# A four-layer graph network on one core: gathers of each destination's newest row spread over three stretches, the constants loaded by two queues, and the edge sums one step earlier

## The chip, the core and the metric

The kernel runs on one core of a Trainium2 chip. The metric is the time of one execution on the device in microseconds (us). A core has TensorE (matmuls, PE in the profile; its weight loads are PEld), VectorE (DVE), ScalarE (ACT), GpSimd (POOL) and SyncE (SP). Each works through its own list of instructions in order, and they meet only at semaphores. A DMA is issued by an instruction of one of the queues (SP's, ACT's or POOL's) and raises a semaphore when it lands.

## What is computed

Four graph layers follow each other, each with a residual and a layer norm around it. There are 50,000 nodes and 12,500 edges of 128 features, float32, with the edges sorted by destination `dst`.

```python
xn = layernorm(x, g1, b1)                                    # layer 0
h = (1 + eps_gin) * xn + segment_sum(relu(xn[src] + edge_attr), dst)
x1 = x + relu(h @ Wg1 + bg1) @ Wg2 + bg2
x = ln(x + x1 + gelu(layernorm(x1, g2, b2) @ Wf1 + bf1) @ Wf2 + bf2)
x = ln(x + (1 + eps) * x + segment_sum(x[dst], src))         # layer 1
h = ((1 + eps) * x + segment_sum(x[src], dst)) @ W1.T + b1   # layer 2, batch norm over nodes
x = ln(x + x + relu(relu(bn(h)) @ W2.T + b2))
q, k, v = x @ Wq + bq, x @ Wk + bk, x @ Wv + bv              # layer 3: softmax over each dst's edges
x = ln(x + segment_sum(alpha * v[src], dst) + x @ Wskip + bskip)
```

## The kernel before

Nodes go in 98 groups of 512 rows (`NG`), the sorted edges in 25 groups of 512 (`EG`), each group in 4 tiles of 128 rows (`R`). Beside the node rows, every edge carries a row of its own, the newest value of its destination, so a node that receives edges is computed in its last edge's row. The table `newest` says where the newest row of a node stands. `map_scatter` fills it; gathers of one number per edge from it give `news_i` (for each `src`) and `newd_i` (for each `dst`). There are 100 of each, one per tile of edges; `newd_i` is first needed late in the second pipeline.

The stages in order:

- **Start.** SP issues 32 DMAs of constants (`const_dmas`, line 436), then writes and reads back three index tables, and loads the first x rows. DVE waits for all constants, then for the tables, and makes the index tiles. POOL waits for both.
- **First pipeline** (`step`, layer 0), 98 node steps and 25 edge steps, the latter in steps 103 to 127 by the group that leaves. In each step DVE makes variances, POOL takes them to the power -0.5 in two instructions ("the root", line 609), and DVE multiplies. In the same step POOL issues gathers, and in the edge part four scatters that add the sums of layer 1 into a table in memory ("the put", line 691; a put waits for the landing of the one before it). The sums of a group are made by a matmul of X with a mask of equal `src` (`q.add`), are copied by ACT into one of two buffers (`sums2`), and then are put (`q.put`).
- **Beats** (layer 1's norm, batch-norm sums of layer 2).
- **Second pipeline** (`step2`, layer 2), 25 edge groups, then 98 node groups, one root per two steps. A step issues two gathers of `newd_i` until step 49.
- **Layer 3** (`l3_step`), 25 edge groups. POOL gathers each group's source rows (`l3_gather`), takes a root, and scatters the output rows. The first six groups, 24 gathers, are issued ahead of the first step.

Of the kernel before, what the change touches and what calls it, by code (L numbers as in the profile page):

```python
# [23 lines left out]
P = 128  # L24
# [23 lines left out]
GATHERED = 6  # L48
STEPS3 = EG + 3
UNITS = 2 * EG  # L50
K2 = EG + NG
STEPS2 = K2 + 12
BATCHES2 = K2 // 2 + 4
# [73 lines left out]
class Step:  # L127


    def __init__(self, s):  # L130
# [9 lines left out]
        self.add = s - 6 - NG if 0 <= s - 6 - NG < EG else None  # L140
        self.put = s - 7 - NG if 0 <= s - 7 - NG < EG else None
# [21 lines left out]
def build(nc, a):  # L163
    ctx = ExitStack()
    with ctx:
# [87 lines left out]
        sums_at = sb("sums_at", [P, 2, R], I32)  # L253
# [8 lines left out]
        sums2 = [w["h"][:], w["xh1"][:]]  # L262
# [84 lines left out]

        POOL_CONST, ROWS_READY, SETUP_DVE, TABLES = 13, 14, 22, 16 * 11
# [85 lines left out]
        def _(sp):  # L434
            for dst, src in const_dmas():
                sp.dma_start(dst, src).then_inc(const_loaded, 16)

            sp.wait_ge(pool_const, POOL_CONST)
# [10 lines left out]
            def load(m):  # L449
                ge(sp, xh1_made, m - 2)  # L450
                ge(sp, xb_made, m - 2)
                ge(sp, xc_made, m - 2)
                row = LAST if m == NG - 1 else m * G
                sp.dma_start(xin3[m % 3], rows4(a["x"][row:row + G, :])).then_inc(x_loaded[m % 3], 16)

            load(0)
            load(1)
# [23 lines left out]
            def step(q):  # L481
# [15 lines left out]
                k = q.s - 5 - NG  # L497
# [88 lines left out]
        def _(pool):  # L586
# [47 lines left out]
            def step(q):  # L634
                s = q.s
                if 0 <= s - 1 < NG:
                    m = s - 1
                    pool.wait_ge(x_loaded[m % 3], 16 * (m // 3 + 1))
                    ge(pool, x1_made, m - 1)
                    POOL.tensor_tensor(xb_ring[m % 2], xin3[m % 3], bcast(bg2r), ALU.add).then_inc(xb_made, 1)  # L640

                for ahead in (3, 2):
# [9 lines left out]

                if s < BATCHES:
# [9 lines left out]
                    inverse_root(rn[:, s % 2, 0, 0:q.width], vv[:, 0:q.width]).then_inc(powc, 1)  # L663
                if s < ET // 2:
# [16 lines left out]
                if q.put is not None:  # L681
# [8 lines left out]
                    for r in range(R):  # L690
                        POOL.indirect_dma_start(Y, bass.IndirectOffsetOnAxis(ap=sums_at[:, k % 2, r:r + 1], axis=0),
                                                sums2[k % 2][:, r, :], None, bounds_check=SPARE + G - 1,
                                                compute_op=ALU.add).then_inc(l1_added[k % 2], 16)
# [1058 lines left out]
```

## Time and profile before

| | us |
|---|---|
| median of 3 runs | 2600.87 (2599.42 to 2600.92) |
| profiled execution, its own time | 2598.2 |
| its span, first to last instruction | 2596.5 |
| busy PE, DVE, POOL, ACT | 2196.4, 2136.5, 1967.3, 1803.0 |
| mean granted TensorE clock, share of full speed | 0.927 |

The profile is of one execution. Times count from the span's start. An engine's busy time is a sum over stages that have different limits, so the table names no bound by itself; what a stage waits for is read from its own rows. A row of the timeline gives start, duration, engine, line, operation and tiles, and in brackets how long the engine had stood idle before it and what ended that. "SPq" is SP's queue issuing DMAs.

### The profile page before, as it was taken

The numbers are of one execution on the slowest core, as the hardware profiler recorded it, in microseconds if no ns is written. First come the engines' busy times: TensorE is split into PE (matmuls) and PEld (weight loads), VectorE is DVE, ScalarE is ACT, GpSimd is POOL, SyncE is SP. The second block draws the span as 40 slices with busy tenths as digits, with TensorE's granted clock in tenths as the row PEclk, the third lists the DMA queues.
The fourth block names the chain that finished last, engine by engine and source line by source line (L and its number), as shares of the span: only waits on it lengthen the run. The fifth ranks groups of instructions, "written<-read, shape, count | busy, mean of one in ns | idle before, by whom it ended". The sixth has DMA issues, their size and how long they took to land. (4 is left out here: it accounts for less than half of the span.)

```text
span 2596.5 us, 45332 instructions
## 1 busy us (share of the span) xinstructions
PE 2196.4 (85%) x12335; PEld 1579.7 (61%) x12335; DVE 2136.5 (82%) x7960; ACT 1803.0 (69%) x3724; POOL 1967.3 (76%) x1511
## 2 busy tenths in 40 slices
PE   3999999999999999999971366565899999688884
PEld 1777777777777777777761355442566776444442
DVE  3888888888888888888872599867899999868886
ACT  2888888888888887554531377763599999745453
POOL 5888888878888888477773477858877885478875
PEclk9999999999999999999985688877999999988887
DMA  3444433322222221133337766634556666411110
GB/s 74 101 113 113 124 104 90 94 66 71 63 72 64 71 65 55 36 44 43 48 41 206 212 197 194 203 96 130 171 193 212 223 222 203 146 44 36 40 37 25
DMA packets 289700, 281.77 MB, mean 109 GB/s; under 512 B 52606, under 2 KB 201454, under 8 KB 289449
## 3 DMA queue, kind: packets, MB, share of 16 engines
q1 hardware_dynamic: 246249, 234.17, 28.9%
q0 software_dynamic: 43200, 44.70, 9.5%
q8 instruction: 103, 1.69, 0.3%
q14 instruction: 148, 1.21, 0.2%
HBM read 137.89 MB, written 142.34 MB: 108 GB/s over the span
## 5 line engine op out<-in xcount | busy, mean ns | idle before, releaser
L609 POOL TENSOR_TENSOR rn<-chv,mhalf 128x4 f32<-128x4 f32 (+2 forms) x368 | 734.9, 2005 | 271.2 <-DVE chv L1381 100.7
L835 PEld LDWEIGHTS pm<-Wf,gT 128*128 128x128 f32 x3936 | 468.3, 192 | 57.8 <-issue 57.8
L835 PE MATMUL pm<-Wf,gT 128*128 128x128 f32 x3936 | 479.3, 275 | 0.0
L829 PE MATMUL pm3a<-w_n,Wf 128*128 128x512 f32 x492 | 260.6, 611 | 3.1 <-ACT w_n L1085 2.8
L829 PE MATMUL pm3b<-w_n,Wf 128*128 128x512 f32 x492 | 252.2, 594 | 0.0
L1049 ACT ACTIVATE gT<-pm3a,bf1c 128x512 f32<-128x512 f32 x246 | 167.2, 680 | 90.3 <-PE pm3a L829 90.3
L1049 ACT ACTIVATE gT<-pm3b,bf1c 128x512 f32<-128x512 f32 x246 | 167.9, 683 | 13.9 <-PE pm3b L829 5.6
L1053 ACT ACTIVATE oB<-ub,ynm 128x128 f32<-128x128 f32 x392 | 170.5, 486 | 0.0
L794 PE MATMUL pT<-ident,w_xh 128*128 128x128 f32 x932 | 142.8, 276 | 27.8 <-ACT w_xh L1079 14.4
L829 PEld LDWEIGHTS pm3b<-w_n,Wf 128*128 128x128 f32 x492 | 93.0, 190 | 118.9 <-issue 85.8
L794 PEld LDWEIGHTS pT<-ident,w_xh 128*128 128x128 f32 x932 | 112.4, 143 | 83.8 <-issue 64.4
L1079 ACT ACTIVATE w_xh<-xin,rn 128x128 f32<-128x128 f32 x264 | 108.8, 482 | 66.1 <-DVE rn L1434 59.8
L1085 ACT ACTIVATE w_n<-pT,cols 128x512 f32<-128x512 f32 x123 | 94.3, 767 | 74.0 <-PE pT L794 73.7
L1294 DVE BATCH_NORM_STATS2 st<-ub 128x6 f32<-128x128 f32 x652 | 141.6, 279 | 4.3
L1402 DVE TENSOR_SCALAR w_xh<-w_x,rn 128x128 f32<-128x128 f32 x492 | 137.3, 342 | 4.7 <-DVE rn L1396 0.3
L1294 DVE BATCH_NORM_STATS2 st<-w_x 128x6 f32<-128x128 f32 x616 | 134.2, 281 | 4.5
L612 POOL DMA_INDIRECT gr<-in_x_dram,src_i x100 | 98.8, 988 | 48.1 <-DVE src_i L1288 24.8
L800 PE MATMUL pm<-Wg,w_r 128*128 128x128 f32 x984 | 131.7, 277 | 2.4 <-ACT w_r L1073 2.3
L612 POOL DMA_INDIRECT news_i<-newest,src_i x100 | 110.8, 1108 | 23.9 <-issue 23.7
L1360 DVE TENSOR_TENSOR ub<-pm,s2b 128x512 f32<-128x512 f32 x123 | 84.6, 688 | 50.1 <-PE pm L835 50.0
L800 PEld LDWEIGHTS pm<-Wg,w_r 128*128 128x128 f32 x984 | 120.5, 193 | 6.0 <-ACT w_r L1073 5.9
L630 POOL DMA_INDIRECT newest<-pos_i,skip_or_dst x100 | 102.1, 1021 | 24.4 <-issue 24.4
(340 smaller groups left out, 6153.1 us busy)
## 6 DMA issues: line engine op xcount, KB each, us to landing
table_y<-oB SPq DMA_DIRECT2D x97, 256.0 KB
xin<-in_x_dram SPq DMA_DIRECT2D x66, 256.0 KB
table_c<-oA SPq DMA_DIRECT2D x65, 256.0 KB, 2.5
out_dram<-s2b SPq DMA_DIRECT2D x65, 256.0 KB
table_y<-X SPq DMA_DIRECT2D x51, 256.0 KB, 3.7
gT<-table_y SPq DMA_DIRECT2D x38, 256.0 KB, 4.5
xin<-table_b SPq DMA_DIRECT2D x34, 256.0 KB, 3.0
table_b<-s2b SPq DMA_DIRECT2D x33, 256.0 KB
```

The source lines that it names most:

```text
L609: return POOL.tensor_tensor(out, in_, mhalf[:, 0:in_.shape[-1]], ALU.pow)
L612: POOL.indirect_dma_start(dst, None, table, bass.IndirectOffsetOnAxis(ap=index, axis=0)).then_inc(s, 16)
L630: POOL.indirect_dma_start(newest, bass.IndirectOffsetOnAxis(ap=skip_or_dst[:, t:t + 1], axis=0), pos_i[:, t:t + 1], None, bounds_check=N - ...
L794: mm = pe.transpose(out[:, r * P:(r + 1) * P], src(r), ident[:])
L800: mm = pe.matmul(out[:, r * D:(r + 1) * D], lhs[:, r, :], rhs, start=True, stop=True)
L829: pe.matmul(pm3[c % 2][:], Wf1[:, c * P:(c + 1) * P], f(w["n2"][:]), start=True, stop=True).then_inc(mm3_done, 1)
L835: mm = pe.matmul(pm4[:, r * D:(r + 1) * D], gT[:, c, r * P:(r + 1) * P], Wf2[:, c, :], start=(c == 0 and r == 0), stop=(c == 3), skip_grou ...
L1049: A.activation(gT[:, c, :], pm3[c % 2][:], ACT.Gelu, bias=bf1c[:, c:c + 1]).then_inc(gelu_made, 1)
L1053: return A.activation(oB[:, ou % 2, r, :], ub[:, ou % 2, r, :], ACT.Identity, scale=ynm[:, (s - 1) % 2, 0, r:r + 1], bias=ynm[:, (s - 1) % ...
L1079: last = A.activation(w["xh1"][:, r, :], x[:, r, :], ACT.Identity, scale=rn[:, b, 0, 4 + r:5 + r], bias=rn[:, b, 1, 4 + r:5 + r])
L1294: last = V.bn_stats(to[:, r, :], src(r))
L1402: last = V.tensor_scalar(w["xh2"][:, r, :], w["x1"][:, r, :], rn[:, b, 0, 12 + r:13 + r], rn[:, b, 1, 12 + r:13 + r], ALU.mult, ALU.add)
```

## The change

1. **Start.** ACT issues the first 24 constants, SP the other 8 in two parts around the tables, after the first two loads of x. ACT makes one dummy ACTIVATE early, so its first table load comes then. In step 0 POOL's root comes ahead of the four gathers.
2. **Sums one step earlier.** `add` and `put` have a lag of 5 and 6 in place of 6 and 7. ACT writes the group's X rows ahead of the gelus of the step. The sums and their indices have three buffers in place of two, so a copy waits for a put that is one older.
3. **`newd_i`.** 25 of the 100 gathers go to steps 101 to 125 of the first pipeline, one each, ahead of the root. One each goes to the 25 edge steps of the second, and two each to its next 25 steps.
4. **Layer 3's first gathers.** 6 of the 24 go between and behind the last three roots of the second pipeline.

```diff
@@ Step
-        self.add = s - 6 - NG if 0 <= s - 6 - NG < EG else None
-        self.put = s - 7 - NG if 0 <= s - 7 - NG < EG else None
+        self.add = s - 5 - NG if 0 <= s - 5 - NG < EG else None
+        self.put = s - 6 - NG if 0 <= s - 6 - NG < EG else None
@@ build
-        sums2 = [w["h"][:], w["xh1"][:]]
+        sums3 = [w["h"][:], w["xh1"][:], w["xhs"][:]]
+        BY_ACT = 24                       # EARLY = 6, PLACES1 = 25
@@ SP
-            for dst, src in const_dmas():
-                sp.dma_start(dst, src).then_inc(const_loaded, 16)
+            load(0)
+            load(1)
+            constants(BY_ACT, BY_ACT + 6)
             sp.wait_ge(pool_const, POOL_CONST)
...
-            load(0)
-            load(1)
+            constants(BY_ACT + 6, None)
             sp.wait_ge(tables_written, 16 * 8)
@@ POOL, step
+            def own_place(t):
+                gather(newd_i[:, t:t + 1], newest, dst_i[:, t:t + 1], newd_got)
+                if s > 0:
+                    unit_gathers(s)
+                if 0 <= s - NG - 3 < PLACES1:
+                    own_place(s - NG - 3)
                 if s < BATCHES:
                     pool.wait_ge(var_made, 5 * (s + 1))
...
+                if s == 0:
+                    unit_gathers(s)
@@ POOL, step2
                     inverse_root(rn[:, i % 2, 0, :], vv[:]).then_inc(c_pow, 1)
-                for t in (2 * q.s, 2 * q.s + 1):
+                    if i == BATCHES2 - 3:
+                        for k in range(3):
+                            pool.wait_ge(c_xst[k], XST[k])
+                        pool.wait_ge(c_turned, NG)
+                        pool.wait_ge(c_y, K2)
+                    if i >= BATCHES2 - 3:
+                        for tile in range((0, 3, 5)[i - BATCHES2 + 3], (3, 5, EARLY)[i - BATCHES2 + 3]):
+                            l3_tile(tile)
+                k = PLACES1 + q.s
+                for t in (k,) if q.s < EG else (k + q.s - EG, k + q.s - EG + 1):
                     if t < ET:
-                        gather(newd_i[:, t:t + 1], newest, dst_i[:, t:t + 1], newd_got)
+                        own_place(t)
@@ ACT
+            for dst, src in list(const_dmas())[0:BY_ACT]:
+                act.dma_start(dst, src).then_inc(const_loaded, 16)
+            act.wait_ge(pool_const, POOL_CONST)
+            A.activation(h_sums[:, 0, 0:1], fresh[:], ACT.Identity)
             act.wait_ge(const_loaded, CONST)
...
-                    ge(act, l1_added[k % 2], 16 * R * (k // 2))
-                    A.copy(f(sums2[k % 2]), pT1[:]).then_inc(l1["rows"], 1)
+                    ge(act, l1_added[(k + 1) % 2], 16 * R * ((k - 1) // 2))
+                    A.copy(f(sums3[k % 3]), pT1[:]).then_inc(l1["rows"], 1)
```

Three places show it in POOL's list. The first is the start, where `gr` is the gather of source rows, `rn` the root, `newest` the scatter of `map_scatter` and `oA` an addition. Before:

```order
L612 DMA gr<-in_x_dram,src_i 128x128 x4
L609 TENSOR_TENSOR rn<-chv,mhalf 128x4
L609 TENSOR_TENSOR rn<-chv,mhalf 128x8
L630 DMA newest<-pos_i,skip_or_dst 50000x1 x2
L640 TENSOR_TENSOR oA<-xin,bg2r 128x512
```

and with the change:

```order
L615 TENSOR_TENSOR rn<-chv,mhalf 128x4
L615 TENSOR_TENSOR rn<-chv,mhalf 128x8
L618 DMA gr<-in_x_dram,src_i 128x128 x4
L636 DMA newest<-pos_i,skip_or_dst 50000x1 x2
L661 TENSOR_TENSOR oA<-xin,bg2r 128x512
```

The same instructions stand there; the four gathers went behind the root. The second place is the end of the first pipeline's edge part, where `table_y` is a put of four scatters. Before:

```order
L691 DMA table_y<-w_xh,sums_at 63312x128 x4
L609 TENSOR_TENSOR rn<-chv,mhalf 128x4 x2
L691 DMA table_y<-w_h,sums_at 63312x128 x4
L609 TENSOR_TENSOR rn<-chv,mhalf 128x4 x2
L691 DMA table_y<-w_xh,sums_at 63312x128 x4
L691 DMA table_y<-w_h,sums_at 63312x128 x4
L691 DMA table_y<-w_xh,sums_at 63312x128 x4
L691 DMA table_y<-w_h,sums_at 63312x128 x4
```

and with the change:

```order
L707 DMA table_y<-w_xhs,sums_at 63312x128 x4
L618 DMA newd_i<-newest,dst_i 128x1
L615 TENSOR_TENSOR rn<-chv,mhalf 128x4 x2
L707 DMA table_y<-w_h,sums_at 63312x128 x4
L615 TENSOR_TENSOR rn<-chv,mhalf 128x4 x2
L707 DMA table_y<-w_xh,sums_at 63312x128 x4
L707 DMA table_y<-w_xhs,sums_at 63312x128 x4
L707 DMA table_y<-w_h,sums_at 63312x128 x4
```

One put fewer stands behind the last root, and a `newd_i` gather stands between put and root. The third place is the second pipeline, at its first roots. Before:

```order
L612 DMA newd_i<-newest,dst_i 128x1 x8
L609 TENSOR_TENSOR rn<-chv,mhalf 128x16
L612 DMA newd_i<-newest,dst_i 128x1 x4
L609 TENSOR_TENSOR rn<-chv,mhalf 128x16
L612 DMA newd_i<-newest,dst_i 128x1 x4
```

and with the change, first there, and then at the last roots of that pipeline, where `xin` is a gather for layer 3:

```order
L618 DMA newd_i<-newest,dst_i 128x1 x4
L615 TENSOR_TENSOR rn<-chv,mhalf 128x16
L618 DMA newd_i<-newest,dst_i 128x1 x2
L615 TENSOR_TENSOR rn<-chv,mhalf 128x16
L618 DMA newd_i<-newest,dst_i 128x1 x2
```

```order
L615 TENSOR_TENSOR rn<-chv,mhalf 128x16 x12
L618 DMA xin<-table_c,news_i 128x128 x3
L615 TENSOR_TENSOR rn<-chv,mhalf 128x16
L618 DMA xin<-table_c,news_i 128x128 x2
L615 TENSOR_TENSOR rn<-chv,mhalf 128x16
L618 DMA xin<-table_c,news_i 128x128 x3
```

Between two roots two gathers stand in place of four, for ten pairs of roots; then once three, and then four as before. At the end the roots, which stood in one block, have gathers between them.

## Rows read from the trace of the kernel before

**Rows 1.** Busy times of stretches: length, PE, PEld, DVE, ACT, POOL, PEclk, DMA share, GB/s

```profile
1085.00:1385.00 300.00, 261.58 (x1632) 200.96 (x1631) 233.41 (x954) 135.51 (x241) 213.28 (x144) 0.94 0.31 42
...
1738.00:1772.00 34.00, 24.61 (x50) 10.48 (x50) 21.11 (x86) 13.17 (x19) 26.25 (x21) 0.50 0.23 66
1772.00:1830.00 58.00, 30.25 (x93) 13.90 (x94) 43.55 (x181) 20.57 (x31) 49.69 (x38) 0.79 0.51 148
```

**Rows 2.** Timeline of the start

```profile
0.80 0.87 SPq L436 DMA_DIRECT2D Wg<-in_L_gnn_Wg_dram  x2
...
15.07 0.91 SPq L436 DMA_DIRECT2D eps<-in_L_gnn_eps_dram  x2
...
19.89 0.15 DVE L1258 TENSOR_SCALAR k<-eps 128x1 f32<-128x1 f32 x1 [19.89 <-DMA eps<-in_L_gnn_eps_dram]
...
24.91 0.23 DVE L1270 CAST rows_f<-rows_i 100x128 f32<-100x128 int32 x1 [4.29 <-DMA rows_i<-src_sorted]
...
28.77 1.15 POOL L612 DMA_INDIRECT gr<-in_x_dram,src_i  x1 [24.84 <-DVE src_i L1288]
...
43.11 3.29 POOL L609 TENSOR_TENSOR rn<-chv,mhalf 128x4 f32<-128x4 f32 x2
```

**Rows 3.** Busy times of 8 to 10 us, columns as in rows 1

```profile
8.00:10.00 2.00, 0.00 (x0) 0.00 (x0) 0.00 (x0) 0.00 (x0) 0.00 (x0) 1.00 0.14 1
```

**Rows 4.** Timeline of one edge step with sums, first pipeline

```profile
1154.48 2.52 POOL L609 TENSOR_TENSOR rn<-chv,mhalf 128x4 f32<-128x4 f32 x2 [2.24 <-DVE chv L1381]
...
1160.94 0.69 ACT L1049 ACTIVATE gT<-pm3a,bf1c 128x512 f32<-128x512 f32 x1 [1.93 <-PE pm3a L829]
...
1164.28 1.64 ACT L1124 ACTIVATE X<-ub,rn 128x128 f32<-128x128 f32 x4
...
1166.72 2.54 POOL L609 TENSOR_TENSOR rn<-chv,mhalf 128x4 f32<-128x4 f32 x2 [2.27 <-DVE chv L1381]
```

**Rows 5.** Page, costliest groups: the gathers of news_i (busy, mean ns)

```profile
L612 POOL DMA_INDIRECT news_i<-newest,src_i x100 | 110.8, 1108 | 23.9 <-issue 23.7
```

**Rows 6.** Timeline, DVE at the end of steps 103 and 104

```profile
1075.17 0.23 DVE L1437 TENSOR_SCALAR ynm<-rn,k 128x8 f32<-128x8 f32 x1
...
1084.99 0.23 DVE L1437 TENSOR_SCALAR ynm<-rn,k 128x8 f32<-128x8 f32 x1
```

**Rows 7.** Timeline, POOL: first scatter of the puts in steps 124 and 129

```profile
1325.43 1.64 POOL L691 DMA_INDIRECT table_y<-w_xh,sums_at  x1
...
1375.77 1.54 POOL L691 DMA_INDIRECT table_y<-w_h,sums_at  x1 [2.52 <-DMA table_y<-w_xh,sums_at]
```

**Rows 8.** Timeline of the second pipeline's edge part

```profile
1746.84 0.80 ACT L1188 ACTIVATE w_xh<-H,bn 128x512 f32<-128x512 f32 x1
...
1750.44 0.80 ACT L1188 ACTIVATE w_r<-H,bn 128x512 f32<-128x512 f32 x1
...
1840.67 0.18 DVE L1634 SCALAR_TENSOR_TENSOR rn<-chs,rn 128x16 f32<-128x16 f32 x1 [1.93 <-POOL rn L609]
...
1843.97 0.18 DVE L1651 SCALAR_TENSOR_TENSOR chv<-chm,chq 128x16 f32<-128x16 f32 x1
...
1844.65 0.94 POOL L612 DMA_INDIRECT newd_i<-newest,dst_i  x1 [0.30 <-issue]
...
1845.62 2.93 POOL L609 TENSOR_TENSOR rn<-chv,mhalf 128x16 f32<-128x16 f32 x1
...
1848.58 0.18 DVE L1634 SCALAR_TENSOR_TENSOR rn<-chs,rn 128x16 f32<-128x16 f32 x1 [1.91 <-POOL rn L609]
```

**Rows 9.** Timeline, POOL: the second pipeline's last roots, layer 3's first gather

```profile
2260.99 2.90 POOL L609 TENSOR_TENSOR rn<-chv,mhalf 128x16 f32<-128x16 f32 x1 [2.31 <-DVE chv L1651]
...
2264.91 2.90 POOL L609 TENSOR_TENSOR rn<-chv,mhalf 128x16 f32<-128x16 f32 x1 [1.03 <-DVE chv L1651]
...
2267.98 1.02 POOL L612 DMA_INDIRECT xin<-table_c,news_i  x1 [0.17 <-issue]
```

**Rows 10.** What POOL waited for from 2268 to 2512 us

```profile
POOL r L609 <- DVE vin L1703: 1.4, 1, 1.4
```

More of the change, by code:

```diff
@@ L48 @@
 GATHERED = 6
+EARLY = 6
 STEPS3 = EG + 3
@@ L52 @@
 STEPS2 = K2 + 12
+PLACES1 = 25
 BATCHES2 = K2 // 2 + 4
@@ L434, in _, with load, constants @@
         def _(sp):
-            for dst, src in const_dmas():
-                sp.dma_start(dst, src).then_inc(const_loaded, 16)
+            def load(m):
+                ge(sp, xh1_made, m - 2)
+                ge(sp, xb_made, m - 2)
+                ge(sp, xc_made, m - 2)
+                row = LAST if m == NG - 1 else m * G
+                sp.dma_start(xin3[m % 3], rows4(a["x"][row:row + G, :])).then_inc(x_loaded[m % 3], 16)
+            def constants(first, end):
+                for dst, src in list(const_dmas())[first:end]:
+                    sp.dma_start(dst, src).then_inc(const_loaded, 16)
+            load(0)
+            load(1)
+            constants(BY_ACT, BY_ACT + 6)
             sp.wait_ge(pool_const, POOL_CONST)
@@ L632, in map_scatter, with unit_gathers @@
                                         oob_is_err=False).then_inc(map_put, 16)
[L634 to L640, printed above, removed]
+            def own_place(t):
+                gather(newd_i[:, t:t + 1], newest, dst_i[:, t:t + 1], newd_got)
+            def unit_gathers(s):
                 for ahead in (3, 2):
@@ L651, in step @@
                             dst_gather(t)
+            def step(q):
+                s = q.s
+                if 0 <= s - 1 < NG:
+                    m = s - 1
+                    pool.wait_ge(x_loaded[m % 3], 16 * (m // 3 + 1))
+                    ge(pool, x1_made, m - 1)
+                    POOL.tensor_tensor(xb_ring[m % 2], xin3[m % 3], bcast(bg2r), ALU.add).then_inc(xb_made, 1)
+                if s > 0:
+                    unit_gathers(s)
+                if 0 <= s - NG - 3 < PLACES1:
+                    own_place(s - NG - 3)
                 if s < BATCHES:
@@ L729, in _, with l3_tile, l3_gather @@
             inverse_root(bn[:, 5:6], bn[:, 4:5]).then_inc(bns["pw"], 1)
+            def l3_tile(tile):
+                g, r = divmod(tile, R)
+                s, _ = l3_got(g)
+                gather(xin6[g % GATHERED][:, r, :], xC, news_i[:, tile:tile + 1], s)
+            def l3_gather(g):
+                for tile in range(R * g, R * g + R):
+                    l3_tile(tile)
             def step2(q):
@@ L749, in _ @@
                 step2(Step2(s))
[L751 to L762 removed]
+            for tile in range(EARLY, R * GATHERED):
+                l3_tile(tile)
             def l3_step(q):
@@ L1104, in step @@
                     y_rows([0, 1])
+                if ou is not None and ou >= NG:
+                    act.wait_ge(nm_made, s)
+                    b = (s - 1) % 2
+                    for r in range(R):
+                        last = A.activation(X[:, R * edge_of(ou) + r, :], ub[:, ou % 2, r, :], ACT.Identity,
+                                            scale=rn[:, b, 0, r:r + 1], bias=rn[:, b, 1, r:r + 1])
+                    last.then_inc(xA_made, 1)
                 gelu(0)
@@ L1119, in step @@
                 gelu(3)
-                if ou is not None and ou >= NG:
-                    act.wait_ge(nm_made, s)
-                    b = (s - 1) % 2
-                    for r in range(R):
-                        last = A.activation(X[:, R * edge_of(ou) + r, :], ub[:, ou % 2, r, :], ACT.Identity,
-                                            scale=rn[:, b, 0, r:r + 1], bias=rn[:, b, 1, r:r + 1])
-                    last.then_inc(xA_made, 1)
             for s in range(STEPS + 2):
```

31 lines of the change are left out of this document (8 added, 23 removed).

## Prediction

> **What bounds the kernel now.** I read the busy times by stretch first, then the timeline wherever two engines are near full, and looked there for the wait that ends last. TensorE has the highest busy sum, but the stages differ. In the edge part of the first pipeline PE is busy 262 of 300 us and DVE 233 [rows 1]; a round of a step takes 12.24 us there, and POOL idles 2.2 us of it ahead of each root, waiting for DVE [rows 4]. So POOL has room there, and the change fills it. In the edge part of the second pipeline it is the other way. POOL goes from its last gather into the root without idling, and DVE stands 1.9 us until the root is there [rows 8]. POOL is the bound. In layer 3 POOL waits only 1.4 us for another engine in 244 us [rows 10]; it is the bound again, from its first gather on. At the start everything waits for one chain: SP issues the constants one by one, they land, the tables are read back, DVE makes indices, and POOL begins at 28.77 us [rows 2].
>
> **The start.** Before, 32 constants are issued from 0.80 to 15.98 us, 0.47 us each. DVE passes its wait at 19.89, 3.9 us behind the last issue. The table casts begin at 24.91, held by the tables [rows 2]. After, ACT issues 24: 0.80 + 24 x 0.47 = 12.1, and 3.9 for the landing gives 16.0. SP needs 1.0 us for two x loads and 2.8 for six constants, and then has the same table chain, which took from 15.98 to 24.91, 8.9 us in all; that ends near 14. So the constants decide: DVE passes at 16.0, its small operations take about 0.8, and the casts come at 16.8, 8.1 us earlier. POOL's work starts at the root (in the shadow of that chain the root was ready 0.6 us after POOL began its gathers), so its list from the root on is about 7.5 us ahead. Up to the next root at 43.11 POOL has no pause of its own, and all its instructions stay [rows 2], so their order moves nothing there. I take 7.3. ACT's price of an issue is in no row. From below it is bounded by SP's 0.47 with a faster landing, where the tables decide, 9.8 us gained. From above it is bounded by POOL's indirect issue of 1.02 [rows 9]: 0.80 + 24.5 + 3.9 = 29.2, then the casts come 5.1 us later than before. I take SP's price, since it is the same kind of direct DMA. ACT's dummy operation is hidden: ACT otherwise waits.
>
> The DMA engines are busy 0.14 of the time while the columns are issued [rows 3]: here the issuing is the time, and the data is not. The Trainium skill says in "DMA: Bandwidth & Descriptors", section "Issuing engines are not separate DMA queues", that a second issuing engine saves only the sequencer's time, usually small beside the DMA. By that rule this term would be near nothing and the sum 7.3 us smaller; by the row it is the whole term.
>
> **Sums one step earlier.** Steps with sums stay 25. The first of them moves from 104 to 103. Step 104 without the sums of a step before takes 9.8 us [rows 6], a full round 12.1 to 12.2 [rows 4], so step 103 and 104 together get about 3.1 us longer. The end gets a put shorter. From step 124 on puts follow each other 50.3 us for five, 10.1 each [rows 7]: each is four issues and a landing that the next waits for. With one put less this is 10.1 off. The last `newd_i` gather (step 125) stands between a put and a root that then is no longer covered: 1.1 + 0.3 us, of which I count 1.0, as 0.4 lies in the wait for the landing. The third buffer loosens ACT's copy, which is not on the chain. Saved: 10.1 - 3.1 - 1.0 = 6.0; I take 5.6. Bounds: 3 if the puts stretch by half a microsecond each, 8 if the third buffer shortens each to 9.6, the last distances' size. ACT's X rows (1.64 us) go ahead of the gelus where ACT idles 1.93 us [rows 4]: nothing. If that cover were gone, each us would delay PE's second layer in 25 steps.
>
> **The 25 gathers in the sum steps.** Each costs 1.11 us [rows 5] and 0.30 to issue, 1.4 of the 2.2 us that POOL idles [rows 4]. Nothing is lost while it stays below 2.2; above, each root comes late, DVE waits for it, and each us costs 22 us.
>
> **The second pipeline.** A period there is 7.91 us: root 2.93 and four gathers of 0.94 + 0.30, 4.98 in all [rows 8]. With two gathers POOL needs 5.4. Then DVE and the root make the loop: from the multiply at 1840.67 to the end of `chv` at 1844.15 is 3.48, then 0.1, root 2.93 and 0.03: 6.55 us. DVE's other work in that period ends at 1846.67, 2.5 us behind `chv` and inside the root. At the lower TensorE clock another bound comes: from 1738 to 1772 the granted clock is 0.50, the lower level of 1.2 GHz [rows 1], and there ACT and PE need 3.60 us a step [rows 8], 7.20 a period. From 1772 to 1830 the clock is 0.79 on average, so about 0.42 of that stretch was at the lower level. So: the first three periods 7.20, seven at 0.58 x 6.55 + 0.42 x 7.20 = 6.82, and one with three gathers, 6.9 to 7.2. From the first root at 1750.5 this is 21.6 + 47.7 + 7.0 = 76.3 in place of 11 x 7.93 = 87.3: 11.0 us saved. After that the four gathers are back and nothing changes. Bounds: 8.0 at the lower clock throughout, 14.3 at the upper throughout.
>
> **Layer 3's gathers.** POOL idles 2.31 and 1.03 us ahead of the last two roots [rows 9]. Six gathers of 1.25 us fill this; the rest delays these roots by 1.7 and 3.5 us, and with them the last output rows of ACT, which layer 3 needs only several us later. POOL's list is shorter by what was idle: 3.3. As POOL bounds layer 3 up to 2512, this is kept. I take 3.2, from 1.5 (ACT's late rows hold up the first group) to 3.6.
>
> **Sum.** 7.3 + 5.6 + 11.0 + 3.2 = 27.1. The profiled execution took 2598.2, 2.7 under the median; with the change its like would be 2571.1. Against the median, 2600.9 - 27.1 = **2573.8**.
>
> **Rivals.**
> 1. *ACT's issues are slow, or the landing is set by the DMA engines.* The start then saves nothing and the time is 2581. For it: no row prices an ACT issue. Against: DMA share 0.14 [rows 3]. Chance 0.14.
> 2. *The second pipeline's edge part goes at the lower clock throughout.* Then it saves 8.0 and the time is 2577. For it: 0.50 and 0.79 [rows 1]. Against: PE's work gets denser. Chance 0.15; it lies in the forecast's own range.
> 3. *A covered gather isn't covered* (the other side). DVE is busy beside it for most of the step, and if a gather takes more than 1.9 us the roots of 22 steps come late. It turns to slower than before when a gather takes 1.9 + 27.1 / 22 = 3.1 us; with 3.5 us the time is 2573.8 + 22 x 1.6 = 2609. Against: 100 like gathers in the same pipeline took 1.11 [rows 5] beside a DVE just as busy. Chance 0.04. The Trainium skill has a rule for it: "SBUF — State Buffer", section "SBUF: two separate sides", says a DVE operation that takes the shared port keeps GpSimd from writing descriptors, and the section after it quotes 3100 ns in place of 620. By these figures this rival would be the case.
> 4. *The change does little of what it says:* the root is late for another reason in both POOL-bound stretches and the start isn't shortened either. Only the tail's 5 us would be left, 2597. Chance 0.04.
>
> The forecast itself has 0.63, with a range of its own from 2567 to 2580. The low bounds of all terms together give 2600.9 - 35.7 = 2565, the high ones without rival 1's loss 2600.9 - 16.8 = 2584. The range is 2564 to 2586; past it lie rival 3, 4 and the worst of rival 1. A measurement of this kernel can tell about 0.2%, 5.2 us, from no change. Slower takes rival 3 and a start that loses with little gained: 0.05; within 0.2%: 0.04; faster 0.91.
>
> **What would show it.** POOL's first root near 21 to 22 us, ahead of the gathers. The rounds of the sum steps still 12.1, POOL idling 0.8 in place of 2.2. The last put's start 13 us earlier, 7.3 of it from the start. In the second pipeline roots 6.5 to 7.2 us apart for ten periods, then 7.9. Layer 3's first gather between two roots, and the 24th about 3.3 us earlier against the stage's own start. Wrong would be: rounds over 12.5, a DVE start behind 20 us, or a period that stays above 7.5.

## The result, and the profile after

The median went from 2600.84 to 2569.17 us (2565.74 to 2575.32 in four runs): a ratio of 0.9882, interval 0.9861 to 0.9903, 31.7 us less. The forecast was 2573.8, within 2564 to 2586. Two more measurements of the same kernel, beside the experiments, gave 2572.49 (ratio 0.9888, 0.9873 to 0.9903) and 2571.33 (0.9884, 0.9867 to 0.9900). So the gain is 28 to 32 us.

The traces give it by stage. The table is worked out from the starts of POOL's roots (the rows below carry the first of them), in two traces of the kernel before and three of the changed one:

| stage, us | before | changed | forecast |
|---|---|---|---|
| start to the root of step 1 | 43.11, 43.13 | 36.41, 37.53, 35.74 | -7.3 |
| to the root of step 102 | 1018.9, 1018.7 | 1018.9, 1018.9, 1018.9 | 0 |
| to the first root of the beats | 333.0, 333.1 | 328.6, 328.5, 327.5 | -5.6 |
| to the second pipeline's first root | 355.4, 356.5 | 356.7, 355.0, 354.4 | 0 |
| to its twelfth root | 87.25, 87.27 | 73.53, 76.31, 73.56 | -11.0 |
| to its third last root | 418.1, 418.0 | 418.2, 418.2, 418.1 | 0 |
| to layer 3's first root | 53.08, 53.03 | 49.94, 50.84, 49.94 | -3.2 |
| to the end | 287.6, 287.6 | 290.2, 291.2, 290.2 | 0 |
| span | 2596.5, 2597.3 | 2572.5, 2576.5, 2568.2 | -27.1 |

The first column of "changed" is the profiled execution of the first measurement, whose own time was 2575.3, the longest of its four. All four terms are there, with about the forecast's sizes. Two rows moved that the forecast held still: the last is 2.6 to 3.6 us longer, and the one before the second pipeline varies by 2.3 us. By the spans of the traces the gain is 20.0 to 29.1 us, where 27.1 was forecast.

The start after, from its timeline. What answers to [rows 2] is that ACT issues, and that POOL's root stands ahead of its gathers:

```profile
0.79 0.90 ACTq L1056 DMA_DIRECT2D Wg<-in_L_gnn_Wg_dram  x2
...
5.59 3.60 ACTq L1056 DMA_DIRECT2D bf1c<-in_L_gnn_bf_dram  x4
...
13.89 0.45 ACTq L1056 DMA_DIRECT2D cols<-in_L_gnn_bk_dram  x1
14.38 1.28 ACT L1058 ACT_TABLE_LOAD   x1 [14.38 <-issue]
...
16.36 0.15 DVE L1286 TENSOR_SCALAR k<-eps 128x1 f32<-128x1 f32 x1 [16.36 <-DMA cols<-in_L_gnn_bk_dram]
...
17.01 0.22 DVE L1298 CAST rows_f<-rows_i 100x128 f32<-100x128 int32 x1
...
21.65 2.66 POOL L615 TENSOR_TENSOR rn<-chv,mhalf 128x4 f32<-128x4 f32 x2 [17.72 <-DVE chv L1409]
24.51 1.18 POOL L618 DMA_INDIRECT gr<-in_x_dram,src_i  x1 [0.20 <-issue]
...
36.41 3.30 POOL L615 TENSOR_TENSOR rn<-chv,mhalf 128x4 f32<-128x4 f32 x2
```

DVE waits for the constant that ACT issued last, and the casts come behind it without a pause, so the constants decide and the tables don't. The four issues of `bf1c` took ACT 3.60 us; in the kernel before, SP had issued the same four in 1.93:

```profile
5.51 1.93 SPq L436 DMA_DIRECT2D bf1c<-in_L_gnn_bf_dram  x4
```

A round with sums after, on POOL, beside [rows 4]: the last scatter of a put, the new gather, the root:

```profile
1100.30 1.53 POOL L707 DMA_INDIRECT table_y<-w_xh,sums_at  x1 [0.30 <-issue]
1102.14 1.04 POOL L618 DMA_INDIRECT newd_i<-newest,dst_i  x1 [0.30 <-issue]
1104.09 2.55 POOL L615 TENSOR_TENSOR rn<-chv,mhalf 128x4 f32<-128x4 f32 x2 [0.91 <-DVE chv L1409]
```

The gather took 1.04 us, and 0.91 of idle time is left of 2.24. The first pipeline's end after, beside [rows 7]:

```profile
1320.14 1.03 POOL L618 DMA_INDIRECT newd_i<-newest,dst_i  x1 [0.30 <-issue]
1321.19 2.10 POOL L615 TENSOR_TENSOR rn<-chv,mhalf 128x4 f32<-128x4 f32 x2
1323.48 1.65 POOL L707 DMA_INDIRECT table_y<-w_xhs,sums_at  x1 [0.19 <-issue]
...
1364.74 1.54 POOL L707 DMA_INDIRECT table_y<-w_h,sums_at  x1 [2.65 <-DMA table_y<-w_xhs,sums_at]
...
1370.29 1.54 POOL L707 DMA_INDIRECT table_y<-w_h,sums_at  x1 [0.30 <-issue]
```

The last put starts 11.0 us earlier than before, where 13 was forecast; 6.7 of that is the start's. Its distance from the put four earlier is 41.3 us, 10.3 each. The root at 1321.19 stands right behind the gather, with no idle time: here the gather isn't covered.

The second pipeline after, one period, beside [rows 8]:

```profile
1761.59 2.96 POOL L615 TENSOR_TENSOR rn<-chv,mhalf 128x16 f32<-128x16 f32 x1 [1.12 <-DVE chv L1679]
1764.74 1.02 POOL L618 DMA_INDIRECT newd_i<-newest,dst_i  x1 [0.19 <-issue]
1766.07 0.95 POOL L618 DMA_INDIRECT newd_i<-newest,dst_i  x1 [0.30 <-issue]
1768.14 2.96 POOL L615 TENSOR_TENSOR rn<-chv,mhalf 128x16 f32<-128x16 f32 x1 [1.13 <-DVE chv L1679]
```

POOL now waits 1.1 us for DVE, and the period is 6.55 us, as forecast for the upper clock. At the pipeline's end, beside [rows 9], gathers fill what was idle ahead of the last two roots:

```profile
2238.02 0.94 POOL L618 DMA_INDIRECT xin<-table_c,news_i  x1 [0.30 <-issue]
2238.99 2.93 POOL L615 TENSOR_TENSOR rn<-chv,mhalf 128x16 f32<-128x16 f32 x1
...
2243.43 0.94 POOL L618 DMA_INDIRECT xin<-table_c,news_i  x1 [0.30 <-issue]
2244.40 2.94 POOL L615 TENSOR_TENSOR rn<-chv,mhalf 128x16 f32<-128x16 f32 x1
...
2282.32 1.04 POOL L615 TENSOR_TENSOR r<-vin,mhalf 128x4 f32<-128x4 f32 x1
```

### The profile page after: what moved, and what is told of

Read it like the earlier page. It is cut to its first block and busy times, and to the rows that moved or that the text cites. A ratio compares the mean times of both kernels' runs of the same rounds, so it can differ in the third digit from the quotient of the medians.

```text
span 2572.5 us, 45332 instructions
## 1 busy us (share of the span) xinstructions
PE 2187.7 (85%) x12335; PEld 1571.1 (61%) x12335; DVE 2137.1 (83%) x7960; ACT 1805.1 (70%) x3725; POOL 1970.8 (77%) x1511
## 5 line engine op out<-in xcount | busy, mean ns | idle before, releaser
L1113 ACT ACTIVATE w_n<-pT,cols 128x512 f32<-128x512 f32 x123 | 94.4, 767 | 83.2 <-PE pT L818 82.8
L618 POOL DMA_INDIRECT newd_i<-newest,dst_i x100 | 99.4, 994 | 27.2 <-issue 27.1
```

What stands on the lines that cost most here:

```text
L618: POOL.indirect_dma_start(dst, None, table, bass.IndirectOffsetOnAxis(ap=index, axis=0)).then_inc(s, 16)
```

## Experiments

All are edits of the changed kernel, except where it is said. Times are compared within one measurement, and where an effect is small, by stages of the traces. Each edit has one trace, so a difference between stages is held against all three traces of the changed kernel.

**The changed kernel again, and a third time.** No edit.

> The changed kernel, unchanged. Its four runs so far lie from 2565.7 to 2575.3 us and the profiled one was the highest, so its trace holds delays that the others lack. Theory: the landing of gathers on SP's and POOL's queues varies from run to run (in the profiled one DVE waited 2.16 us for one landing ahead of the root at 1698.6 us) and the last groups of layer 3 took 1.8 us more; a second trace then shows the second pipeline's periods (6.55 us) and the start (root at 21.65) unchanged to 0.1 us, and other numbers between 1340 and 1740 us and behind 2480 us. Rival: the delays belong to the change; then they come again at the same places. Time expected: 2569, within 2565 to 2575.

> The changed kernel, unchanged, beside the version with two more edits, on the same chip: 2569 to 2573 us, and a ratio to the kernel before of 0.988 to 0.989. Theory: the second pipeline's first twelve roots take 72.4 us (upper clock throughout, 6.52 to 6.55 a period) plus 0.65 us for each period at the lower clock, up to 76.3. Rival: this stretch takes another time that the clock doesn't explain.

Measured: 2572.49 and 2571.33. The first expectation held in part. The 2.16 us of waiting for a landing ahead of the root at 1698.6 didn't come again in these two. It isn't this execution's alone, though: at the same place the kernels with the sums at their old lag, with no early gathers and with 30 constants by ACT waited 2.6, 1.9 and 1.9 us, and their stages between the pipelines are long too (358.1, 356.0 and 357.5 us, beside the first trace's 356.7 and at most 355.0 in the other traces with the change). The extra time behind layer 3's first root did come again. The start was to be the same to 0.1 us, with the first root at 21.65, and wasn't: that root came at 23.09 and 21.31. The periods of 6.55 us weren't the same either. The second pipeline took 76.3 us in the second trace and 73.6 in the third, and in the second trace its roots are 7.20 us apart as long as the clock is low:

```profile
1747.12 2.97 POOL L615 TENSOR_TENSOR rn<-chv,mhalf 128x16 f32<-128x16 f32 x1 [1.81 <-DVE chv L1679]
...
1754.32 2.96 POOL L615 TENSOR_TENSOR rn<-chv,mhalf 128x16 f32<-128x16 f32 x1 [1.77 <-DVE chv L1679]
...
1761.52 2.96 POOL L615 TENSOR_TENSOR rn<-chv,mhalf 128x16 f32<-128x16 f32 x1 [1.77 <-DVE chv L1679]
```

The third trace has two periods of 7.20 us, at a clock of 0.90, and its 73.6 us is what the second expectation gives for two (72.4 + 2 x 0.65 = 73.7).

**No gathers in the first pipeline.** The 25 go back, two in each step of the second.

```diff
-PLACES1 = 25
+PLACES1 = 0
-                for t in (k,) if q.s < EG else (k + q.s - EG, k + q.s - EG + 1):
+                for t in (2 * q.s, 2 * q.s + 1):
```

> The changed kernel with the gathers of newd_i where they were before: none in the first pipeline, two in each step of the second from its first. Theory: POOL's root and four gathers set the second pipeline's edge period, so it goes back from 6.55 to 7.92 us for eleven periods, and the time is 13.7 us longer, less what 25 gathers in steps 101 to 125 of the first pipeline cost (0.1 us in all if they are covered): 2583. The granted clock there falls back below 1.0 after 1755 us, as PE has more pauses. Rival 1: the lower clock set the period before and the change got a better clock by chance; then the period stays below 7.2 and the time is under 2577. Rival 2: the covered gathers cost the 1.5 us that steps 103 and 104 took more than forecast; then the time is 2581 or less.

Measured: 2584.01 (ratio to the kernel before 0.9933, 0.9919 to 0.9947), 11.5 over the changed kernel beside it. The period is back at 7.91 us, with the root right behind the fourth gather:

```profile
1758.42 2.93 POOL L615 TENSOR_TENSOR rn<-chv,mhalf 128x16 f32<-128x16 f32 x1
...
1765.36 0.94 POOL L618 DMA_INDIRECT newd_i<-newest,dst_i  x1 [0.30 <-issue]
1766.33 2.93 POOL L615 TENSOR_TENSOR rn<-chv,mhalf 128x16 f32<-128x16 f32 x1
```

The stretch is 87.3 us. From the root of step 102 to the beats it took 327.1 in place of 328.6, 328.5 and 327.5: the 25 gathers cost 0.4 to 1.5 us in the first pipeline. In the seventeen rounds from step 106 to 123 it is 0.3 us, 12.11 us a round with the gather and 12.09 without; the rest lies in the last rounds.

What the clock did in that stretch is seen in the busy times of it (first to twelfth root; length, PE, PEld, DVE, ACT, POOL, PEclk, DMA share, GB/s), first of this kernel, then of the kernel before in its second trace, then of the changed kernel in its first and second:

```profile
1734.51:1821.82 87.31, 54.32 (x154) 25.26 (x154) 65.42 (x265) 33.05 (x49) 74.89 (x56) 0.72 0.49 142
```

```profile
1751.41:1838.68 87.27, 52.32 (x154) 24.10 (x154) 65.37 (x265) 32.95 (x49) 74.91 (x55) 0.76 0.49 142
```

```profile
1740.65:1814.18 73.53, 41.51 (x149) 19.86 (x150) 64.06 (x262) 31.69 (x48) 55.17 (x34) 0.90 0.55 163
```

```profile
1739.92:1816.23 76.31, 53.51 (x149) 24.87 (x150) 64.99 (x262) 31.71 (x48) 55.17 (x34) 0.69 0.53 157
```

With four gathers the length is 87.3 us at a clock of 0.72 and of 0.76. With two it is 73.5 at 0.90 and 76.3 at 0.69. Over all traces of kernels with one gather a step there, the length follows how many periods of 7.20 us come first: 72.9 us with one, 73.1 with one and a second of 6.7 (two traces), 73.5 or 73.6 with two (three traces), 74.8 or 74.9 with four (two traces), and 76.3 with six (two traces). At the stretch's start the clock is at its lower level in every trace. In the three traces with four gathers the clock fell again two or three times after its first rise; in eleven traces of nine kernels with two gathers or none it rose once, between 1746 and 1787 us, and stayed. So rival 1 of this expectation is wrong for the kernel before, and half right for the changed one: with POOL out of the way, the clock is what varies its time.

**The sums at their old lag.**

```diff
-        self.add = s - 5 - NG if 0 <= s - 5 - NG < EG else None
-        self.put = s - 6 - NG if 0 <= s - 6 - NG < EG else None
+        self.add = s - 6 - NG if 0 <= s - 6 - NG < EG else None
+        self.put = s - 7 - NG if 0 <= s - 7 - NG < EG else None
```

> The changed kernel with the sums at their old place, a lag of 6 and 7 steps; three buffers and the early X rows stay. Theory: a whole put (10.1 to 10.3 us) comes back at the end of the first pipeline, and steps 103 and 104 get shorter by what they lost, 4.6 us in the trace, of which the one gather in each is at most 0.3: about 4.5 to 5.5 us longer, 2574. Rival: the third buffer and the early X rows brought the gain, not the lag; then the time stays within 1.5 us of 2569 and the last put starts where it does now.

Measured: 2579.79, 7.3 over the changed kernel beside it, where 4.5 to 5.5 was expected. Root of step 102 to the beats: 333.3 us, 4.7 to 5.8 more than in the three traces of the changed kernel. By the stage the theory holds, and the rival is out; the rest of the 7.3 lies in stages that this edit doesn't touch and that vary. From the root of step 102 to that of 105 it is 32.2 us again, though ACT's X rows still go ahead of the gelus: these cost nothing, as forecast.

**Two buffers for the sums.** `sums2` and `k % 2` in place of `sums3` and `k % 3`, and a copy waits for the put two before it.

```diff
-                    ge(act, l1_added[(k + 1) % 2], 16 * R * ((k - 1) // 2))
+                    ge(act, l1_added[k % 2], 16 * R * (k // 2))
```

> The changed kernel with two buffers for the sums and their indices in place of three; the lag of 5 and 6 and the early X rows stay. Theory: in the tail a copy waits for the put two before it and not three, but puts are issued one after the other and each waits for the landing of the last, so the chain of the last puts keeps its 10.1 to 10.3 us each and the time stays within 1.5 us of 2572. Rival: the copy by ACT then lies between two puts, as in the tail before, where POOL waited for ACT's copy 0.65 to 2.67 us ahead of four puts; then the first pipeline ends 2 to 5 us later.

Measured: 2570.62, and 327.9 us from step 102 to the beats: not longer than with three (327.5 to 328.6). A gain by the third buffer isn't seen; the rival is out.

**The start of before.**

```diff
-            load(0)
-            load(1)
-            constants(BY_ACT, BY_ACT + 6)
+            constants(0, None)
...
-            for dst, src in list(const_dmas())[0:BY_ACT]:
-                act.dma_start(dst, src).then_inc(const_loaded, 16)
...
-                if s == 0:
-                    unit_gathers(s)
```

> The changed kernel with the start of before: all constants by SP, the x loads behind the tables, no early dummy operation of ACT, the root of step 0 behind the four gathers. Theory: the issuing of 32 constants by one queue sets the start; POOL's root of step 1 comes 6.7 us later, and all behind it too: 2576. Rival: a part of these 6.7 us is lost again by the time of the first beats, since the put chain and the landings absorb it; then the time is 2571 to 2573.

Measured: 2580.86, 8.4 over the changed kernel beside it. The root of step 1 is at 43.29 us, 5.8 to 7.6 later than in the three traces. At the first root of the beats 4.6 to 7.4 us of it are left. So 0.1 to 1.3 us are lost on the way, much less than the rival's time would need. The time of 2576 was missed by 5 us all the same: in this trace the end took 292.7 us, the longest of all (below).

**ACT issues 30 constants.** `BY_ACT = 30`.

> The changed kernel with 30 of the 32 constants issued by ACT and 2 by SP. Theory: ACT's issues at 0.48 us each decide when DVE starts, since in every trace of the changed kernel's start DVE waited for ACT's last constant; six more make it 6 x 0.48 = 2.9 us later: DVE passes its wait at 18.3 to 20.7 us in place of 15.4 to 17.8, and POOL's first root comes at 23.6 to 26.0. Rival: the landing of the transfers decides, not their issue; then DVE passes at the same 15.4 to 17.8 us. One time alone tells nothing here: 2573 to 2578.

Measured: 2577.8 in one run. ACT's last issue starts at 15.05, and DVE passes at 20.18:

```profile
20.18 0.15 DVE L1286 TENSOR_SCALAR k<-eps 128x1 f32<-128x1 f32 x1 [20.18 <-DMA eps<-in_L_gnn_eps_gin_dram]
```

That is inside the theory's 18.3 to 20.7 and outside the rival's. But the issue came only 0.9 to 2.1 us later than the 12.94 to 14.15 in the traces with 24; the rest is a landing of 5.1 us. So issue and landing both have a part, and this run alone doesn't part them. What stands in front of the last constant changed too: here, as in the kernel before, three loads of 64 KB (`bg2r`, `bf2r`, `bsr`). In the kernel before the twelve columns of 0.5 KB right ahead of these three landed 2.0 to 2.1 us behind their issue, and the last three constants, behind them, 4.0 to 4.3.

**Six gathers each in steps 103 and 104,** one in 101, 102 and 105 to 115, none later.

```diff
-                if 0 <= s - NG - 3 < PLACES1:
-                    own_place(s - NG - 3)
+                for t in range(PLACED[s - 1], PLACED[s]):
+                    own_place(t)
```

> The changed kernel with its 25 gathers of newd_i in the first pipeline at other steps: one in 101 and in 102, six in 103 and in 104, where POOL idles 7.9 and 9.0 us ahead of the root, one each in 105 to 115, none in 116 to 125. Theory: six gathers at 1.25 us stay covered there, and the last two steps lose the wait for an uncovered gather, 1.9 us in two traces against the kernel without these gathers: 1.4 to 1.9 us faster, 2570. Rival: gathers in a row slow DVE or the sums of steps 103 and 104 (these two already took 1.5 us more than forecast); then the roots of steps 104 and 105 come later than now by over 0.5 us each and nothing is gained.

Measured: 2569.42. The six stay covered, and POOL idles 1.29 and 2.53 us behind them:

```profile
1067.91 2.54 POOL L615 TENSOR_TENSOR rn<-chv,mhalf 128x4 f32<-128x4 f32 x2 [1.29 <-DVE chv L1413]
...
1080.74 2.54 POOL L615 TENSOR_TENSOR rn<-chv,mhalf 128x4 f32<-128x4 f32 x2 [2.53 <-DVE chv L1413]
...
1335.14 1.78 POOL L711 DMA_INDIRECT table_y<-w_h,sums_at  x1 [1.23 <-DMA table_y<-w_xhs,sums_at]
```

The root of step 125 came 1.9 us sooner, counted from step 106, as the theory says. But the put at 1335.14 then waited 1.23 us for the landing of the put before, and step 102 to the beats took 328.2, inside the changed kernel's 327.5 to 328.6. The expected 1.4 to 1.9 us were wrong: in the tail the chain of puts decides, and not the roots.

**Two gathers in each step, none in the second pipeline's edges.**

```diff
-                    own_place(s - NG - 3)
+                    own_place(2 * (s - NG - 3))
+                    own_place(2 * (s - NG - 3) + 1)
```

> The changed kernel with 50 gathers of newd_i in the first pipeline, two in each step of 101 to 125, and none in the edge steps of the second. Theory: POOL idles 0.9 us ahead of each root of a step with sums and one gather there takes 1.03 + 0.30 us, so a second one makes each of 19 such rounds 0.4 to 0.5 us longer, and about 1.3 us more goes in each of the last two steps: 11 us longer there. The second pipeline gains nothing, since DVE and the root make its period of 6.55 us at the upper clock and ACT and PE that of 7.20 us at the lower: 2583. Rival 1: gathers beside puts stretch one another and a round gets over 1 us longer; then 2592 or more. Rival 2: POOL still sets the second pipeline's period with two gathers; then the period falls below 6.4 us and about 4 us come back: 2579 or less.

Measured: 2568.80, with a ratio to the kernel before of 0.9879 (0.9862 to 0.9895), no different from the changed kernel's. The expected 2583 missed by 14. The second pipeline came out as the theory has it, with 6.52 us a period and POOL idle for 3.58, so rival 2 is out. A round with sums was 12.17 us in place of 12.11, not 12.55:

```profile
1124.48 1.53 POOL L708 DMA_INDIRECT table_y<-w_h,sums_at  x1 [0.30 <-issue]
1126.32 1.03 POOL L618 DMA_INDIRECT newd_i<-newest,dst_i  x1 [0.30 <-issue]
1127.66 0.98 POOL L618 DMA_INDIRECT newd_i<-newest,dst_i  x1 [0.30 <-issue]
1128.67 2.19 POOL L615 TENSOR_TENSOR rn<-chv,mhalf 128x4 f32<-128x4 f32 x2
```

The page's "x2" of a root are two instructions with a pause between them; here they took 2.18 or 2.19 us together in place of 2.54. A root that starts late has no pause inside, so the room was 2.24 + 0.36 = 2.60 us and not 2.24, and two gathers at 1.03 + 0.30 need 2.66: 0.06 a round, as measured. Up to the beats it still lost 3.8 us against the changed kernel's 328.5: 1.0 in the seventeen rounds from step 106 to 123, 0.4 in the round before these, and 2.2 in the two rounds behind them. The time doesn't show it: the second pipeline took 72.4 at a clock of 0.95, and the end was 2.6 us shorter (below).

**All of layer 3's first gathers behind the last root.** `EARLY = 0`.

> The changed kernel with all 24 first gathers of layer 3 behind the last root of the second pipeline, as before. Theory: POOL idles again ahead of the last two roots, and the first root of layer 3 comes 2.0 to 3.1 us later, which the POOL-bound groups keep: 2575. From the root at the start of the last three to the first of layer 3 it is 53.1 us, against 49.9 and 50.8 now. Rival: in two traces of the changed kernel the stage from layer 3's first root to the end took 2.6 to 3.6 us more than before; if the early gathers cause that, it falls back to 269.5 us and nothing is lost: 2572.

Measured: 2576.35, where the others of this measurement had 2568.8 to 2570.6. From the third last root to layer 3's first it took 54.2 us, against 49.9, 50.8 and 49.9, and against 53.1 expected:

```profile
2238.53 2.90 POOL L615 TENSOR_TENSOR rn<-chv,mhalf 128x16 f32<-128x16 f32 x1 [2.57 <-DVE chv L1679]
2242.45 2.90 POOL L615 TENSOR_TENSOR rn<-chv,mhalf 128x16 f32<-128x16 f32 x1 [1.03 <-DVE chv L1679]
2287.22 1.04 POOL L615 TENSOR_TENSOR r<-vin,mhalf 128x4 f32<-128x4 f32 x1
```

The end took 291.4 us all the same, so the early gathers don't cause its extra time, and the rival is out.

**The kernel before, a second trace.** No edit.

> The kernel before, unchanged, for a second trace. Theory: its second pipeline's edge part takes 87.3 us from the first root to the twelfth whatever the clock does, as POOL sets it; in the changed kernels it took 72.4 to 76.3, by how long the lower clock lasted. The stretch from layer 3's first root to the end, 287.6 us in its first trace, took 287.6 to 292.7 in the others with no order by their edits, so here it may be up to 5 us longer. Rival: this stretch is 287.6 again, and the longer ones belong to the change. Time 2598 to 2606.

Measured: 2599.01. The second pipeline's stretch is 87.27 us and the end 287.6, both as in the first trace. That speaks for the rival, but it doesn't settle it. Of the twelve traces with the change or a part of it, eight have an end of 290.0 to 292.7 us, among them all three of the changed kernel; four have 287.6 to 288.4: no gathers in the first pipeline, two each, six each in two steps, and the sums at their old lag. Most of the difference shows in the busy times from layer 3's nineteenth root to the end (columns as above): of the kernel before (second trace), the changed one, the one with two gathers a step, and the one with the old start.

```profile
2519.46:2597.20 77.74, 41.49 (x184) 24.29 (x182) 54.70 (x136) 33.51 (x69) 41.53 (x39) 0.81 0.07 24
```

```profile
2492.77:2572.50 79.73, 43.49 (x180) 25.57 (x180) 54.96 (x136) 32.55 (x67) 42.17 (x39) 0.78 0.07 23
```

```profile
2492.02:2569.80 77.78, 41.72 (x185) 24.50 (x183) 54.82 (x136) 33.64 (x69) 41.42 (x39) 0.81 0.07 24
```

```profile
2492.86:2575.70 82.84, 48.30 (x189) 28.34 (x188) 54.87 (x136) 33.72 (x69) 41.51 (x39) 0.73 0.07 22
```

The same work takes 77.8 us at a granted clock of 0.81, 79.7 at 0.78 and 82.8 at 0.73; the other traces have 77.8 or 77.9 at 0.80 to 0.81, and 79.7 to 80.6 at 0.78. That is 1.9 to 2.0 us of the changed kernel's 2.6 to 3.6. The other 0.6 to 1.6 us lie ahead of the nineteenth root, and no cause was sought for them. POOL no longer sets the pace there: it waits for DVE ahead of its roots, and ACT for PE. From 2475 to 2536 us of the changed kernel the list of waits has (total, times, longest):

```profile
ACT H L1261 <- PE pm L1006: 10.8, 6, 2.3
ACT H L1248 <- PE pT L818: 10.4, 6, 2.4
POOL r L615 <- DVE vin L1731: 7.9, 5, 3.0
```

PE is busy about half of that stretch, in pieces, and its clock changes between the levels. The low spells fall at other places of the work in other kernels. The kernel with six gathers each in two steps holds every part of the change and has the short end, so no part of it costs this as such. Why the spells fall where they do is open.

**Two more edits, for a faster version.** The gathers in steps 103 and 104 as above, 22 constants by ACT, and the table `newest` written behind the reads of the tables.

```diff
-        BY_ACT = 24
+        BY_ACT = 22
-            sp.wait_ge(tables_written, 16 * 8)
+            sp.wait_ge(tables_written, 16 * 7)
...
+            sp.dma_start(newest.rearrange("(p r) o -> p (r o)", p=MAP_P), own_row).then_inc(c_est, 16)
```

> The changed kernel with two more edits. The gathers of newd_i in the first pipeline stand at other steps, as in the run with six in steps 103 and 104; that saved 0.4 us in the first pipeline. At the start ACT issues 22 constants, SP 4 ahead of the tables and 6 behind, and the write of the large table newest goes behind the reads of the tables, with its own wait in POOL. Theory: ACT's last constant is two issues earlier, so DVE starts 0.9 us sooner if the tables are there by then: 1 to 1.5 us less in all, which is inside what a measurement can tell: ratio to the changed kernel 0.999 to 1.000. Rival: the write of newest, now late, holds POOL's first scatter; then POOL idles behind its first gathers and the root of step 1 comes later than now, 1 to 3 us slower.

Measured: 2572.30, ratio to the kernel before 0.9892 (0.9875 to 0.9909), where the changed kernel beside it has 0.9884 (0.9867 to 0.9900). It isn't faster. ACT's last issue is 2.7 us earlier than in the changed kernel's first trace, and DVE passes 0.9 later:

```profile
11.23 0.46 ACTq L1062 DMA_DIRECT2D cols<-in_L_gnn_beta_dram  x1
...
17.26 0.15 DVE L1292 TENSOR_SCALAR k<-eps 128x1 f32<-128x1 f32 x1 [17.26 <-DMA cols<-in_L_gnn_beta_dram]
```

and the busy times from 16 to 18 us:

```profile
16.00:18.00 2.00, 0.63 (x2) 0.29 (x2) 0.68 (x9) 0.00 (x0) 0.00 (x0) 1.00 1.00 329
```

Neither theory nor rival held: DVE started later, and POOL doesn't idle ahead of its first scatter (its root of step 1 came 1.2 us later than in the changed kernel's third trace, as late as the root of step 0 did). The DMA engines are busy all of the time from 16 to 18 us (share 1.00, 329 GB/s): SP, ahead of its old time, had started the large loads of rows and tables at 11.45 to 14.19, and the last small constant landed 6.0 us behind its issue. In the changed kernel's first trace that distance was 2.5 us, and the share 0.42:

```profile
14.00:16.36 2.36, 0.00 (x0) 0.00 (x0) 0.00 (x0) 1.49 (x2) 0.00 (x0) 1.00 0.42 85
```

In the changed kernel's second trace the distance was 4.3 us, and the share 0.98 from 16 to 18 us. So of these three traces the landing was late in the two where large loads kept the DMA engines busy, and early in the one where they did so less; no run moved these loads alone. The Trainium skill says in "DMA: Bandwidth & Descriptors", section "Issuing engines are not separate DMA queues", that transfers of all issuing engines interleave on the same 16 DMA engines; these traces agree, with 6.0 and 4.3 us in place of 2.5.

## Why the prediction held, and where it did not

1. **What bounds.** Right at the three places. POOL had room in the rounds with sums (0.91 of 2.24 us left), and was the bound in the second pipeline's edges: taking two gathers away shortened the period by 1.36 us, and giving them back restored it.
2. **The start: 7.3 forecast, 6.7 measured (5.6 to 7.4 in three traces).** The casts came at 17.01 where 16.8 was forecast, and this closeness is in part luck, for two terms were off by about 2 us in opposite directions. The issuing was to be over at 12.1, at 0.47 us each. It was over at 14.3: most of ACT's issues did take 0.48, SP's price, but the four of `bf1c` took 3.60 together, and others had pauses too. In the nine traces with 24 constants on ACT it was over at 13.4 to 14.7, so this is the rule and not one execution; why ACT's queue is held up there is open. The landing was taken as a fixed 3.9 us behind the end of the last issue, and was 2.0 in this trace and 1.9 to 3.8 in the nine. The 3.9 was read from a constant behind three loads of 64 KB, while ACT's last constant is a column with none right in front of it in its queue; in the second trace, where the landing did take 3.8, DVE passed at 17.80 and the term was 5.6 and not 7.3. Two steps more missed. The table chain was said to end near 14; its reads were issued only from 13.77 on, so it is nearly as late as the constants. And POOL's list from its first instruction to the next root took 14.8 us in place of 14.3, so "their order moves nothing" is 0.4 us off. The second issuer helped because the queue's time was what counted (share 0.14, [rows 3]), and undoing the start cost 8.4 us. The rule that the prediction cites from the Trainium skill for this ("DMA: Bandwidth & Descriptors", section "Issuing engines are not separate DMA queues") would have put the term near nothing, and the traces decide against that here.
3. **Sums one step earlier: 5.6 forecast, 4.4 to 5.6 measured.** From the root of step 105 to the last scatter it is 278.3 us in place of 287.2, 8.9 less; 9.1 was forecast (10.1 less 1.0). What failed is the step "step 103 and 104 together get about 3.1 us longer": from the root of step 102 to that of 105 it took 36.7 us in place of 32.1, 4.6 more. It isn't the gathers: without them it was 36.6. Nor is it the X rows: with them and the old lag it was 32.2. The full round was forecast for one step more, but three rounds got longer, by 1.9, 2.2 and 0.4 us. The third buffer, bounded at up to 0.5 us a put, brought nothing that a trace shows.
4. **The gathers in the rounds with sums.** Covered, as forecast: 12.11 us a round against 12.10. The threshold was too low, as the root itself holds 0.36 us of slack. Rival 3 is far off: the gathers took 1.03 us beside a busy DVE. The 3100 ns that the Trainium skill quotes for a DMA of GpSimd beside a copy on DVE ("SBUF — State Buffer", section "A bandwidth-pool intuition that's wrong (but worth ruling out)") didn't appear in any trace; the longest gather of `newd_i` took 1.29 us.
5. **The second pipeline: 11.0 forecast, 13.7, 11.0 and 13.7 measured.** Both periods were right to 0.01 us, 6.55 at the upper clock and 7.20 at the lower. What failed is the step "seven at 0.58 x 6.55 + 0.42 x 7.20": it carried the clock of before over to a kernel in which PE's work is denser. In the three traces of the changed kernel the clock rose once and stayed, behind two, six and two periods of 7.20. The second trace has the forecast's length (76.3) by luck: six periods of 7.20, one of 6.75 and three of 6.55, in place of three of 7.20 and seven of 6.82, since its rise came last of all, at 1787 us. Rival 2, the lower clock throughout with 79.3 us, came in no trace. The bound of 14.3 is a little low: the prediction's own periods at the upper clock, ten of 6.55 and one of 6.9 to 7.2, give 14.6 to 14.9.
6. **Layer 3's gathers: 3.2 forecast, 3.1, 2.2 and 3.1 measured.** The two roots came 1.4 and 2.9 us late, for 1.7 and 3.5 forecast, and layer 3 kept the gain, as its first root shows.
7. **Not forecast:** the end, 2.6 to 3.6 us longer, most of it at a lower granted clock. In the first trace the terms are 6.7 + 4.4 + 13.7 + 3.1 = 27.9, less 2.6 at the end and 1.3 between the pipelines, 24.0 of span. The median gains 28 to 32, so the sum of 27.1 is somewhat low; the profiled executions were the longest in two of three measurements. What the shorter ones did is not in a trace; the start (2.4 us over nine traces), the second pipeline (3.9) and the end (5.1) vary by enough.

## What to carry to other kernels

Read in each stage which engine goes into its critical operation without idling, and move its side work to where it idles ahead of one. Count as room the pause inside the operation too, and work out the next bound at both levels of the clock, for the clock itself will be another one. At the start, count issuing and landing apart, each from rows of a load of the same size at the same place in its queue: here two errors of 2 us hid each other, and a small load landed later where large ones were in front of it or beside it.

## What the runs showed of the hardware

- The granted clock is part of the outcome. Two spreads go with it: 5.1 us of difference in the last 78 to 83 us of kernels that do the same work there (0.73 to 0.81), and 3.9 us in the second pipeline's edges (0.69 to 0.95).
- The landing of a 0.5 KB load was 2.5 us behind its issue at a DMA share of 0.42, 4.3 with a share of 0.98 at its end, and 6.0 us with one of 1.00.
- The same four issues of `bf1c` took 1.93 us on SP's queue alone, and 2.89 to 3.60 on ACT's in the nine traces where ACT issues 24 constants beside SP's six. With 22 and 30 on ACT they took 2.16 and 2.15.
- A gather of 128 numbers took POOL about 1 us and 0.30 to issue, beside puts and beside a busy DVE, one alone or six in a row; the longest took 1.29. The page of the changed kernel has the mean over all 100:

```profile
L618 POOL DMA_INDIRECT newd_i<-newest,dst_i x100 | 99.4, 994 | 27.2 <-issue 27.1
```
